# Residues of a weight matrix: an ACT negation and an adding DMA between SBUF tiles in place of a POOL subtraction

**Profiler page.** The page is one execution under the profiler, slowest core; times in us unless marked ns, Lnnn a source line. Parts: engine busy times, 40 slices in busy tenths (PEclk is TensorE's granted clock), DMA queues, the critical chain, the costliest instruction groups (busy, mean ns, idle before and its releaser), DMA issues. The chain is left out here.

```text
span 501.8 us, 7225 instructions
## 1 busy us (share of the span) xinstructions
PE 488.4 (97%) x2312; PEld 406.4 (81%) x2312; DVE 339.2 (68%) x588; ACT 160.2 (32%) x276; POOL 128.6 (26%) x104
## 2 busy tenths in 40 slices
PE   4989999999999999999999999999999999999997
PEld 4989988888888888888887888888888888888882
DVE  0886598579957996689957934742785574542586
ACT  1642341114111311253323222422433373342412
POOL 1780063334444434477990000000000000000000
PEclk9998999999999999999999999999999999999999
DMA  8999303920193009622891084059013000000000
GB/s 195 310 230 201 75 1 67 220 49 1 41 233 63 0 20 247 154 82 72 181 228 23 2 231 105 0 122 212 0 24 143 16 0 1 1 0 0 1 1 1
DMA packets 23980, 44.60 MB, mean 89 GB/s; under 512 B 2413, under 2 KB 2449, under 8 KB 23953
## 3 DMA queue, kind: packets, MB, share of 16 engines
q1 hardware_dynamic: 15442, 27.50, 23.3%
q10 hardware_dynamic: 8512, 16.78, 15.1%
HBM read 44.26 MB, written 0.01 MB: 88 GB/s over the span
## 5 line engine op out<-in xcount | busy, mean ns | idle before, releaser
L435 PE MATMUL ps<-x_hl,w_hl 128*128 128x512 f32 (+1 forms) x576 | 212.5, 369 | 2.5 <-issue 2.3
L437 PE MATMUL ps<-x_hl,w_hl 128*128 128x512 f32 (+1 forms) x576 | 212.1, 368 | 0.0
L436 PE MATMUL ps<-x_hl,w_hl 128*128 128x512 f32 (+1 forms) x576 | 211.1, 367 | 0.0
L435 PEld LDWEIGHTS ps<-x_hl,w_hl 128*128 128x128 f32 x576 | 109.3, 190 | 21.1 <-issue 2.1
L437 PEld LDWEIGHTS ps<-x_hl,w_hl 128*128 128x128 f32 x576 | 109.2, 190 | 18.2
L436 PEld LDWEIGHTS ps<-x_hl,w_hl 128*128 128x128 f32 x576 | 109.3, 190 | 18.1
L321 ACT CAST x_hl<-xT 128x512 fp32r<-128x512 f32 (+1 forms) x96 | 56.0, 585 | 164.4 <-PE ps L437 81.0
L589 DVE TENSOR_TENSOR x_hl<-xT,x_hl 128x512 fp32r<-128x512 f32 (+1 forms) x96 | 66.2, 691 | 51.6 <-ACT x_hl L321 49.4
L578 DVE STREAM_TRANSPOSE xT<-x_raw 128x512 f32<-128x512 f32 (+1 forms) x96 | 58.9, 646 | 22.5 <-DMA x_raw<-in_r_x_dram 22.2
L589 DVE TENSOR_TENSOR x_hl<-h,x_hl 128x512 fp32r<-128x512 f32 (+1 forms) x48 | 37.5, 788 | 35.2 <-ACT x_hl L321 35.1
L290 POOL TENSOR_TENSOR xT<-xT,x_hl 128x512 f32<-128x512 f32 x32 | 41.4, 1294 | 72.5 <-DVE x_hl L589 71.3
(11 more groups left out here) (82 smaller groups left out, 333.2 us busy)
## 6 DMA issues: line engine op xcount, KB each, us to landing
x_raw<-in_r_x_dram SPq DMA_DIRECT2D x12, 1024.0 KB, 11.9
x_raw<-in_r_x_dram ACTq DMA_DIRECT2D x12, 1024.0 KB, 14.8
h<-in_L_rec_W_dram SPq DMA_DIRECT2D x32, 256.0 KB, 11.7
x_raw<-in_r_x_dram ACTq DMA_DIRECT2D x8, 512.0 KB, 11.6
x_raw<-in_r_x_dram SPq DMA_DIRECT2D x8, 512.0 KB, 9.7
x_raw<-in_L_rec_W_dram SPq DMA_DIRECT2D x1, 2048.0 KB, 9.4
xT<-in_L_rec_W_dram SPq DMA_DIRECT2D x1, 128.0 KB, 2.1
xT<-in_L_rec_Wc_dram SPq DMA_DIRECT2D x1, 32.0 KB, 2.9
```

The costliest lines, as they stand in the source:

```text
L435: pe.matmul(acc, w_hi_ap, x_hi_ap, start=start, stop=False)
L436: pe.matmul(acc, w_hi_ap, x_lo_ap, start=False, stop=False)
L437: return pe.matmul(acc, w_lo_ap, x_hi_ap, start=False, stop=stop)
```

**Old kernel.**

| What | Value |
|---|---|
| median of 3 runs | 500.09 us (499.73 to 501.54) |
| span of the profiled execution | 501.8 us |
| PE busy | 488.4 us (97%) |
| DVE busy | 339.2 us (68%) |
| ACT busy | 160.2 us (32%) |
| POOL busy | 128.6 us (26%) |
| POOL subtraction for W1's residues (L284), both halves | 32 times, 45.8 us |
| ACT cast of W1's second half (L315), one | 617 ns |
| load of a 256 KB slice of W1, issue to landing, median of the 12 issued from 195 to 300 us | 3.1 us |
| load of 1024 KB of x by SP, the same stretch | 12.4 us |
| PE's wait for a pair product from 195 to 300 us | 1.1 us, once |

**Computes.**

```python
def reference(x, W1, b1, g1, beta1, W2, b2, g2, beta2, W3, b3, Wc, bc):   # x: 2048 x 32 x 64, float32
    gram = jnp.einsum('bnd,bmd->bnm', x, x)
    pairs = gram[:, _IU, _JU]                      # 496 pairs of features
    flat = x.reshape(x.shape[0], -1)               # 2048 x 2048
    h = _batchnorm(jax.nn.relu(flat @ W1 + b1), g1, beta1)   # W1: 2048 x 1024
    h = _batchnorm(jax.nn.relu(h @ W2 + b2), g2, beta2)      # W2: 1024 x 512
    hof = h @ W3 + b3
    inter = jnp.concatenate([hof, pairs], axis=1)
    return inter @ Wc + bc
```

**Patch.** For W1's second half, ACT writes the cast slice (hi) and then its negative into the place of the residue. POOL, in place of subtracting, issues a DMA that adds the staged raw slice to it. The semaphore of that DMA, one for each slice, now releases TensorE and the staging buffer. The first half stays as it was.

```diff
@@ -153,6 +153,8 @@
         x_lo = sem("x_lo")
         w_hi = sem("w_hi")
         w_lo = sem("w_lo")
+        w_minus_hi = sem("w_minus_hi")
+        w_residue = [sem(f"w_residue{k}") for k in range(KT)]
         pe_steps = sem("pe_steps")
         m_done = sem("m_done")
         prod_done = sem("prod_done")
@@ -219,8 +221,10 @@
             def load_w1(s, k):
                 if s:
 
+                    sp.wait_ge(w_lo, KT)
                     sp.wait_ge(w_hi, KT + max(k - W_STAGE + 1, 0))
-                    sp.wait_ge(w_lo, KT + max(k - W_STAGE + 1, 0))
+                    if k >= W_STAGE:
+                        sp.wait_ge(w_residue[k - W_STAGE], 16)
                 sp.dma_start(w_stage(s, k), w1_v[k, :, :, s * HALF:(s + 1) * HALF]).then_inc(w_loaded[k], 16)
 
             load_w1(0, 0)
@@ -275,14 +279,17 @@
             pool.affine_select(out=ident, in_=ident, compare_op=ALU.not_equal, fill=1.0, base=0,
                                pattern=[[-1, P]], channel_multiplier=1).then_inc(pool_set, 1)
 
-            def lo_of_w1(s, k):
-
-                pool.wait_ge(w_loaded[k], 16 * (s + 1))
-                pool.wait_ge(w_hi, s * KT + k + 1)
-                if s:
-                    pool.wait_ge(pe_steps, (V_B - 1) * KT + k + 1)
-                pool.tensor_tensor(w_hl[:, k, 1, :], w_stage(s, k),
+            def lo_of_w1(k):
+
+                pool.wait_ge(w_loaded[k], 16)
+                pool.wait_ge(w_hi, k + 1)
+                pool.tensor_tensor(w_hl[:, k, 1, :], w_stage(0, k),
                                    w_hl[:, k, 0, :].bitcast(FP32), ALU.subtract).then_inc(w_lo, 1)
+
+            def add_w1_to_minus_hi(k):
+
+                pool.wait_ge(w_minus_hi, k + 1)
+                pool.dma_start(w_hl[:, k, 1, :].bitcast(FP32), w_stage(1, k), accum_op=ALU.add).then_inc(w_residue[k], 16)
 
             def x_plus_lo(v, k):
 
@@ -292,13 +299,13 @@
 
 
             for k in range(KT):
-                lo_of_w1(0, k)
+                lo_of_w1(k)
             with pool.Fori(1, TILES) as n:
                 for k in range(KT):
                     x_plus_lo(n + 1, k)
 
             for k in range(KT):
-                lo_of_w1(1, k)
+                add_w1_to_minus_hi(k)
                 x_plus_lo(V_B, k)
 
         @block.scalar
@@ -313,6 +320,9 @@
                 if s:
                     act.wait_ge(pe_steps, (V_B - 1) * KT + k + 1)
                 act.copy(w_hl[:, k, 0, :], w_stage(s, k)).then_inc(w_hi, 1)
+                if s:
+                    act.wait_ge(w_hi, KT + k + 1)
+                    act.mul(w_hl[:, k, 1, :], w_hl[:, k, 0, :].bitcast(FP32), -1.0).then_inc(w_minus_hi, 1)
 
             def hi_of_x(v, k, many, cols=slice(0, NT), first=False):
                 act.wait_ge(turned, v * KT + k + 1)
@@ -400,7 +410,6 @@
                 hi_of_x(V_B, k, True)
                 if k == TURNED_EARLY + 1:
                     reload_x(act, V_B + 1, 1, (2, 3))
-            act.wait_ge(w_lo, 2 * KT)
             with act.Fori(1, TILES - 1) as n:
                 tile1(1, n + V_B, n, n + 1)
             tile1(1, V_END - 1, TILES - 1, None)
@@ -444,7 +453,10 @@
                     pe.wait_ge(x_lo, v * KT + k + 1)
                     if weights_new:
                         pe.wait_ge(w_hi, s * KT + k + 1)
-                        pe.wait_ge(w_lo, s * KT + k + 1)
+                        if s:
+                            pe.wait_ge(w_residue[k], 16)
+                        else:
+                            pe.wait_ge(w_lo, k + 1)
                     for m in range(MT):
                         if k == 0 and reuse_banks:
                             pe.wait_ge(h1_ready, (v - 2) * MT + m + 1)
```

**Forecast.** TensorE was taken to set the pace, its one gap a matter of DMA: 3 to 4 us of traffic ahead of x, less about 1 us from POOL's earlier start, gave 500.1 + 3 = 503.1 us, range 499.0 to 508.5.

**Outcome.** Run time went up by 1.4%.

| | before | after |
|---|---|---|
| median, 4 runs each | 500.40 us (499.73 to 501.54) | 508.19 us (507.34 to 508.70) |
| ratio | | 1.014 (95% interval 1.011 to 1.017) |
| span of the profiled execution | 501.8 us | 506.7 us |
| POOL busy | 128.6 us | 119.2 us |
| ACT busy | 160.2 us | 170.0 us |

The change made the kernel 7.8 us slower (1.4%) by the medians. The two spans differ by 4.9 us only, because the profiled execution of before came 2.6 us later to the pass in question (its first cast of W1's second half starts at 208.22, after's at 205.60); so positions in this pass are compared with ACT's issue of its half of the next x tile, at 239.85 before and at 237.24 after.

What follows compares the result with a forecast made beforehand.

Steps and rivals of the forecast that it cites:

- the old wait of 1.1 us: First pass over W1's second half: TensorE's one gap, waiting for VectorE's product from late x; at most about 1.1 us winnable.
- the one forecast: First pass over W1's second half: TensorE waits for the pair product because x lands later, 3 us net.
- Neither the removed subtraction nor the negation on ACT is on the path.: First pass over W1's second half: TensorE sets the pace; POOL's subtractions and ACT's 16 negations, about 0.6 us each, cost nothing.
- The adding DMA competes with saturated DMA engines, by about 1.5 MB or 7 to 8 us of their time.: Stretch from 238 to 256 us and x load behind: engines 0.90 busy; about six 256 KB residues add this traffic.
- x lands about 3 us later, 3 to 4 us for traffic ahead of it and 1 us given back since POOL starts earlier.: SP's x load, behind the weight load residue 11 releases: about half the added traffic goes ahead; earlier POOL returns about 1 us.
- forecast 5.7: Residue 11 on POOL: without queueing, after cast 11 at 243.56 and negation, the adding DMA can start near 245.5 us.
- the forecast 4 us or less: Residue 11's adding DMA: landing in 4 us or less, it would land no later than the subtraction ended.
- Residues are ready some steps ahead of TensorE, so the late x is the only wait.: First pass over W1's second half: weights are prepared some steps ahead, so only the gap behind x, about 1.1 us, counts.
- A late x stalls TensorE microsecond for microsecond.: TensorE's pair matmul, behind VectorE's product from x: every microsecond x lands later costs TensorE a microsecond.

**Why the prediction was right in direction and too small in size.**

The main cause: while the next x tile is loaded, the DMA that adds a weight slice to its negated rounded part lands in 9.9 us (3.6 us before those loads begin), and TensorE, which had no spare time in this pass, waits for two of the residues that it makes, 1.86 us at step 9 and 4.44 us at step 13 of 16 (counted from 0), and then runs about ten matmuls at the lower clock. Shown by two runs: with the x loads beside it cut to 1/16 the DMA landed in 3.7 us and the kernel took 0.9984 of the time of before; with POOL adding in place of the DMA, and all else as changed, it took 0.9995. What it is in the x loads that slows the DMA (the engines' time, or the order in which the queues are served) no run separates.

The sum: waits 6.3 us, plus the lower clock (from 266.15 to 271.13 us 12 matmuls took 4.98 us, and at the full clock's 0.23 us each they take 2.8), 2.2 us, less the old wait of 1.1 us that they hide: 7.4 us. Measured 7.8.

The direction came out as forecast, by another wait than the one forecast. The measured 508.19 us lies just inside the range of 499.0 to 508.5, but no term of the prediction's sum leads beyond 503.1: that the range holds it is owed to its width, and is luck as far as the mechanism goes.

Point by point:

- *Neither the removed subtraction nor the negation on ACT is on the path.* Right: the negation with POOL adding cost nothing measurable, and POOL's 9 us of relief bought nothing.
- *The adding DMA competes with saturated DMA engines, by about 1.5 MB or 7 to 8 us of their time.* Right: from 238 to 262 us it moved 1.31 MB and took 29.9% of the engines' 24 us, 7.2 us.
- *x lands about 3 us later, 3 to 4 us for traffic ahead of it and 1 us given back since POOL starts earlier.* Mis-sized: it lands 5.1 us later. POOL did issue residue 11 as early as thought (5.9 us after ACT's issue of x, forecast 5.7), but the DMA took 9.9 us and not the forecast 4 us or less, for which the prediction showed no row, and SP issues x only after the weight load that this residue releases. So nothing was given back, and SP issued 6.1 us later. The x load itself took 15.0 us, no longer than before; the delay came through the release, not through x's own bandwidth. The trace of before held the warning: beside the x loads its own 256 KB weight slices took 6.8 to 9.4 us to land, while the 3.1 us given for such a load is a median over twelve, eight of them issued before the x loads began.
- *Residues are ready some steps ahead of TensorE, so the late x is the only wait.* This is the step that failed. The lead is about four steps, some 12 us (slice 9 is cast at 234.52, and TensorE is ready for it at 246.77). At step 9 cast and negation (1.3 us), POOL's turn to issue (2.8 us) and a landing of 9.85 us use it up; no run moved POOL's issue ahead. At step 13 slice 13 itself came late, because its staging buffer was freed by the landing of residue 9. With eight staging buffers in place of four only the wait at step 9 was left and the kernel took 503.8 us (ratio 1.0027).
- *A late x stalls TensorE microsecond for microsecond.* The mechanism is real but was hidden: with TensorE taking no residues in this pass x came 6.5 us later than before, TensorE waited 6.0 us more for the products behind it (7.1 against 1.1 us, the longest wait 5.92), and the kernel took 511.0 us, 1.019 of before. In the changed kernel that product is ready at about 271.8 us and TensorE, already held up, asks for it at 274.34.
- *The lower clock after a wait* was missing from the sum: 2.2 us.

The Trainium skill, "DMA: Bandwidth & Descriptors", section "SWDGE vs HWDGE vs iDMA", says that DMAs issued from GpSimd and those of SP or ACT feed different queues of each DMA engine, which serves them in turn. The trace agrees as far as it goes: from 238 to 262 us all three queues moved data, POOL's with 29.9% of the engines' time, SP's with 41.9% and ACT's with 34.4%; the order of service no run shows.

**What to carry to other kernels.**

A compute step that becomes a DMA meets the DMA engines at their busiest, not at their average: size its landing in the stretch where they are saturated (here 9.9 us against 3.6), several transfers in flight together, and set that against the lead of what waits for it. Transfers of the same size that already run in that stretch give the size: here the weight slices of the kernel before, at 8.6 us. Where the landing also releases a buffer, the delay comes round again with each pass through the buffers, and holds up what is queued behind the load that waits. When two waits end close together, removing one shows the other; price both.

**What the runs showed of the hardware.**

- The adding DMA costs the DMA engines more for a byte than the loads from HBM: over the whole run of the kernel after, POOL's queue moved 4.20 MB in 4.9% of the engines' time, SP's 27.50 MB in 22.5%, so 5.9 against 4.1 us of all engines per MB. From 205 to 237 us, beside hardly anything but weight loads, it was 6.4 against 2.9 (2.10 MB in 41.9% of 32 us, 1.84 MB in 16.7%). The page of the kernel after (packets, MB, share):

```profile
q1 hardware_dynamic: 15442, 27.50, 22.5%
...
q0 software_dynamic: 2304, 4.20, 4.9%
```

- Issuing it held POOL for about 0.86 us each, against 1.29 to 1.75 us for the subtraction that it replaced.
- TensorE's clock fell to its lower level (1.2 GHz) after a wait of 4.44 us, and with eight staging buffers after one of 2.64 us; after the wait of 1.86 us the granted clock of the stretch stayed at 1.00. These are single waits and give no limit. In four stretches of the kernel after around the longer wait, the granted clock is the third number from the end:

```profile
258.00:262.00 4.00, 3.72 (x17) 2.69 (x15) 3.21 (x5) 1.22 (x2) 4.00 (x4) 1.00 1.06 208
262.00:266.00 4.00, 0.00 (x0) 0.00 (x0) 0.00 (x0) 0.00 (x0) 0.20 (x1) 0.74 1.09 244
266.00:270.00 4.00, 3.85 (x9) 3.10 (x10) 1.03 (x2) 0.21 (x1) 0.00 (x0) 0.50 0.66 139
270.00:274.00 4.00, 4.00 (x17) 3.23 (x17) 3.78 (x7) 1.03 (x2) 0.00 (x0) 0.90 0.00 0
```
